# Attention visits with gathered values and sums, finer feed-forward portions and other buffer counts, in a two-layer transformer kernel on eight cores

## The chip, the cores and the metric

The kernel runs on the 8 cores of one Trainium2 chip, each core on two of the 16 sequences, with no exchange between cores. The time is that of the slowest core, in microseconds (us). TensorE is called PE, VectorE DVE, ScalarE ACT, GpSimd POOL, and SyncE SP; SP's queue issues most DMAs.

## The reference

Two layers on x [16, 2048, 1024], each y = x + LN(f(LN(x))) twice:

```
x = x + LN(attn0(LN(x)))      # one head, Q, K, V = X@W + b, softmax(tril(QK')/32), rows times V's column sums
x = x + LN(ffn0(LN(x)))       # r = sigmoid(xr@Wr'), k = relu(xk@Wk')^2, out = r * (k@Wv')
x = x + LN(attn1(LN(x)))      # 16 heads of 64: softmax(QK'/8) V, then gelu, @Wpost, plus its input
x = x + LN(ffn1(LN(x)))       # h = silu(x@Wg') * (x@Wu'), h@Wd', hidden width 3072, int32 weights / 127
```

The change concerns the last two lines.

## The kernel before, in words

A core walks its 4096 rows in 8 groups G of 512 tokens (four of each sequence). Phase A1 does layer 0's attention, A2 its feed-forward and the second layer's queries, keys and values (written to memory), and phase B the second layer's attention and feed-forward.

**Attention in phase B** (`att`) is a generator over 64 jobs J = 8 G + pc: a job is one group of 512 queries and one pair of heads, against all 2048 keys in NT = 16 tiles of 128. For a tile, `scores` (L1169) makes two matmuls, one per head, in the upper and lower 64 rows of the array (L1178, L1180), into one of two PSUM pairs (`n % 2`); ACT turns the 128x1024 result into probabilities by one exponential (the helper's line L95) into one of four buffers c_pt. `weigh` (L1187) multiplies them with the values (L1196, two matmuls of 64 columns wide, summed over the job in bank p_t), `add_up` (L1200) sums them with ones (L1203, four matmuls of 32 columns wide and 256 long, into p_n). One visit, that is one `next` of the generator, makes the scores of two tiles and then weighs and sums the two tiles of the visit before. After a job's last tile `finish` (L1209) has DVE copy the sums and values out of PSUM (L1213, L1214; the latter is what PE waits for before the next job's first values), take reciprocals (L1220, two), spread them with eight copies (L1228) and multiply (L1235) into c_a. `finish` also issues the load of job J + NK's queries, keys and values (`load_job`, L1103), with NK = 3 sets of buffers.

**Feed-forward** (`ffn`, L1460) is a second generator. For G it makes, for group G - 2, the down projection (`down`, L1427, 48 matmuls per row tile), and for group G - 1 the GELU on ACT (`gelu`), the output projection (`w_post`, L1322, 16 matmuls per row tile, then DVE, POOL and ACT for two layer norms, a store, a transposing DMA into c_h and the load of a later c_x), and gate and up (`gate_up`, L1379 and L1391: 24 chunks of 8 + 8 matmuls; ACT makes a tanh of gate's bank, DVE multiplies twice). It yields after every 8 matmuls, and says what they cost (8 U, U = 0.22 us).

**The order of the work** is fixed when the program is built. `run` (L1492) walks the feed-forward generator and calls attention visits so that the share of visits done keeps up with the share of cost:

```
while da < n_att and da * cf <= df * ca:
    next(att)
```

with n_att = 64 visits a group. The GELU yields -48 U, which holds visits back for 48 matmuls; those left over at the group's end are made without feed-forward between them. Work of other engines is put off with `B.after(us, fn)` and called when the planner's own clock (`B.tick`) has come so far, or when a token is needed (`B.until`). Each engine does its instructions in the order in which they were issued; a wait holds everything behind it in its queue.

**The start of attention.** In A2's last group, one visit is made, and then five after each of the eight query/key projections (`qk`, 16 matmuls, L760). `run` makes visits alone until 64 are done, and after the 48th (L1503) `start` (L1128) makes every engine wait for all work issued so far, a barrier, and then loads the weights: c_wp and c_wd from POOL's queue, converted from wider types, and c_x, c_wg and c_wu from SP's. Then come groups 1 to 9, with attention beside groups 1 to 7.

Of the kernel before, what the change touches and what calls it, by code (L numbers as in the profile page):

```python
# [17 lines left out]
NT = 16  # L18
# [102 lines left out]
class Norm:  # L121
# [3 lines left out]
    RING = 8  # L125

    def __init__(self, B, name, eps):
        self.B, self.eps = B, eps
        self.t = B.sb(name, 18 * self.RING, F32)
        self.done = [None] * self.RING  # L130
        self.n = 0
# [498 lines left out]
class PhaseA2:  # L630
# [379 lines left out]
    def run(self, left, PB):  # L1010
# [5 lines left out]
        for G in range(8):  # L1016
# [16 lines left out]
            if G == 7:  # L1033
# [21 lines left out]
class PhaseB:  # L1055


    NK = 3
    NW = 3

    def __init__(self, B, W, SCR):
# [6 lines left out]
        self.pvs = B.sb("c_pvs", TG, F32)  # L1068
        self.rows = B.sb("c_rows", 256, F32)
        aa0 = B.sb("c_a0", DC * TG, BF16)  # L1070
# [5 lines left out]
        self.pt = [B.sb(f"c_pt{i}", 1024, BF16) for i in range(4)]  # L1076
# [4 lines left out]
        self.h3 = B.sb("c_h3", DC * TG, BF16)  # L1081
        self.aa = [aa0, B.sb("c_a1", DC * TG, BF16)]
# [7 lines left out]
        self.pop = Norm(B, "c_pop", EPS)  # L1090
        self.pre = Norm(B, "c_pre", EPS)
        self.pof = Norm(B, "c_pof", SILU_EPS)
# [62 lines left out]
    def att(self):  # L1155
# [7 lines left out]
        p_o, p_l = B.p_t[:].bitcast(F32), B.p_n[:]  # L1163
        ps_free = [list(B.pair_left[0]), list(B.pair_left[1])]
        pt_free = [None] * 4
        st = dict(ev=None, sums=None)
        prev = []

        def scores(J, tc):  # L1169
# [12 lines left out]
            ACT.wait(t, pt_free[n % 4], B.until(B.negm_tok, s))  # L1182
            te = B.act(self.pt[n % 4][:], bank, AF.Exp, bias=B.negm[:, s * 8 + pc: s * 8 + pc + 1])
            ps_free[b] = [te]
            return J, tc, n % 4, te

        def weigh(J, tc, k, te):  # L1187
# [5 lines left out]
            PE.wait(te)  # L1193
            fl = dict(start=(tc == 0), stop=(tc == NT - 1), skip_group_check=True)
            for hd in range(2):
                nc.tensor.matmul(p_o[hd * 64:(hd + 1) * 64, :], v_[:, tc * 128 + hd * 64: tc * 128 + (hd + 1) * 64],  # L1196
                                 p[:, hd * 512:(hd + 1) * 512], tile_position=(0, hd * 64), **fl)
            pt_free[k] = fl, p

        def add_up(J, tc, k, te):  # L1200
            fl, p = pt_free[k]
            for qd in range(4):
                ins = nc.tensor.matmul(p_l[qd * 32:(qd + 1) * 32, 0:256], B.ones[:, 0:32],  # L1203
                                       p[:, qd * 256:(qd + 1) * 256], tile_position=(0, qd * 32), **fl)
            pt_free[k] = PE.inc(ins)
            if tc == NT - 1:
                finish(J, pt_free[k])

        def finish(J, t_pe):  # L1209
            G, pc = divmod(J, 8)  # L1210
            self.job_pe[J] = t_pe
            DVE.wait(t_pe, B.until(self.a_tok, divmod(J - 1, 8)) if J else None)
            t_s = DVE.inc(v.tensor_copy(self.rows[:], p_l[:, 0:256]))  # L1213
            t_cp = st["ev"] = DVE.inc(v.tensor_copy(self.pvs[:], p_o))  # L1214
            self.load_job(J + NK)

            def piece(q4):
                DVE.wait(t_s)
                part = self.rows[:, q4 * 128:(q4 + 1) * 128]
                DVE.inc(v.reciprocal(part, part))  # L1220
# [10 lines left out]
            def last():  # L1231
                DVE.wait(DVE.tok())
                if G >= 2:
                    DVE.wait(self.wpo_pe[G - 2])
                self.a_tok[(G, pc)] = DVE.inc(v.tensor_tensor(  # L1235
                    self.aa[G % 2][:, pc * TG:(pc + 1) * TG], self.pvs[:], self.sums[:], op=ALU.mult))

            for k2 in range(2):
                B.after(2.5 + 2.0 * k2, lambda k2=k2: piece(k2))
                B.after(6.5 + 2.0 * k2, lambda k2=k2: place(k2))  # L1240
            B.after(10.5, last)
# [360 lines left out]
```

How the kernel before makes its waits and increments, by code:

```python
    def wait(self, *toks):  # L38
        for t in toks:
            if t is None:
                continue
            src, val = t
            if val > self.seen.get(src.name, 0):
                self.e.wait_ge(src.sem, val)
                self.seen[src.name] = val
# [1 line left out]
    def inc(self, ins):  # L47
        ins.then_inc(self.sem, 1)
        self.n += 1
        return (self, self.n)
# [1 line left out]
    def dma(self, ins):  # L52
        ins.then_inc(self.sem, 16)
        self.n += 16
        return (self, self.n)
```

## Time and profile before

| | us |
|---|---|
| three runs | 3330.82, 3331.06, 3332.09 (median 3331.06) |
| span of the profiled execution, slowest core | 3332.5 |
| spans of the eight cores | 3320.1 to 3332.5 |
| PE busy (matmuls) | 3087.7 (93%) |
| ACT busy | 1853.7 (56%) |
| DVE busy | 1565.9 (47%) |
| POOL busy | 668.8 (20%) |
| mean granted PE clock | 0.973 |

A run's time and the span of its profile differ by little; the profiled execution has no time of its own beside its span, which is 1.4 us above the median. Phase B's first scores begin at 1245.5 us; the barrier of `start` ends at 1373.3, the first gate matmul begins at 1506.2, and from about 1671 on the groups repeat every 244.4 us until 2894.

A row of a view by time gives start, duration, engine, line, operation, what is written and read, and how many instructions were merged; in square brackets stands how long the engine had been idle and what ended it. A matmul's duration includes its way through the array, so successive ones overlap, and the distance between starts tells what one costs. PE is the matmuls, PEld the weight loads.

### The profile page before, as it was taken

The numbers are of one execution on the slowest core, as the hardware profiler recorded it, in microseconds if no ns is written. First come the engines' busy times: TensorE is split into PE (matmuls) and PEld (weight loads), VectorE is DVE, ScalarE is ACT, GpSimd is POOL, SyncE is SP. The second block draws the span as 40 slices with busy tenths as digits, with TensorE's granted clock in tenths as the row PEclk, the third lists the DMA queues.
The fourth block names the chain that finished last, engine by engine and source line by source line (L and its number), as shares of the span: only waits on it lengthen the run. The fifth ranks groups of instructions, "written<-read, shape, count | busy, mean of one in ns | idle before, by whom it ended". The sixth has DMA issues, their size and how long they took to land.

```text
span 3332.5 us, 54668 instructions; the slowest of 8 cores (3320.1 to 3332.5 us)
## 1 busy us (share of the span) xinstructions
PE 3087.7 (93%) x19462; PEld 1214.9 (36%) x19462; DVE 1565.9 (47%) x2808; ACT 1853.7 (56%) x1948; POOL 668.8 (20%) x1157
## 2 busy tenths in 40 slices
PE   6899997999999998779999999999999999999988
PEld 3444443444444432213333333333333333333333
DVE  3455576655665533343444344344354354354332
ACT  2344433333333337876676676776776776776521
POOL 1244435322233220020030030030030030030111
PEclk9899998999999999979999999999999999999999
DMA  7344648343454431664444344344344353253242
GB/s 165 111 144 138 171 108 192 99 120 106 116 133 111 105 106 63 140 148 139 134 121 137 123 124 138 119 136 133 112 146 128 113 157 126 98 163 118 78 146 93
DMA packets 226906, 421.44 MB, mean 126 GB/s; under 512 B 84048, under 2 KB 108624, under 8 KB 225488
## 3 DMA queue, kind: packets, MB, share of 16 engines
q1 hardware_dynamic: 213936, 378.10, 35.9%
q0 software_dynamic: 12704, 39.85, 7.8%
q8 instruction: 161, 2.64, 0.3%
q14 instruction: 105, 0.86, 0.1%
HBM read 357.06 MB, written 104.86 MB: 139 GB/s over the span
## 4 chain that ended last, share of the span: by engine, by line
PE 73%; DVE 8%; ACT 7%; issue 5%; DMA 4%; POOL 2%; SPq 1%; DVEq 0%; ACTq 0%; POOLq 0%
PE ps L1379 11%; PE ps L1391 10%; PE ps L767 9%; PE ps L1427 8%; PE p_t L1196 7%; PE ps L760 6%; PE ps L1178 6%; ACT c_pt L95 4%; PE p_n L1203 4%; PE ps L523 3%; PE ps L366 2%; PE ps L1322 2%; PE p_n L464 2%; DMA c_v<-s_v 1%; DMA r_xa<-s_x 1%
## 5 line engine op out<-in xcount | busy, mean ns | idle before, releaser
L95 ACT ACTIVATE c_pt<-ps,negm 128x1024 bf16<-128x1024 f32 x1024 | 1075.1, 1115 | 225.8 <-PE ps L1180 224.4
L1178 PE MATMUL ps<-c_q,c_k 64*128 64x512 bf16 x1024 | 330.4, 386 | 94.9 <-ACT c_pt L95 79.2
L1379 PE MATMUL ps<-c_h,c_wg 128*128 128x512 bf16 x1536 | 367.5, 382 | 14.1 <-DMA c_h<-c_h 14.1
L1391 PE MATMUL ps<-c_h,c_wu 128*128 128x512 bf16 x1536 | 365.5, 381 | 0.0
L1427 PE MATMUL ps<-c_wd,c_hh 128*128 128x512 bf16 x1536 | 353.0, 383 | 6.8 <-DVE c_o L1328 4.6
L1180 PE MATMUL ps<-c_q,c_k 64*128 64x512 bf16 x1024 | 332.7, 388 | 0.0
L1196 PE MATMUL p_t<-c_pt,c_v 128*64 128x512 bf16 x2048 | 323.2, 396 | 2.2 <-DVE c_pvs L1214 1.9
L1385 DVE SCALAR_TENSOR_TENSOR c_th<-c_th,ps 128x512 f32<-128x512 f32 x192 | 132.1, 688 | 391.9 <-ACT c_th L95 391.9
L151 POOL TENSOR_SCALAR c_pof<-c_pof 128x1 f32<-128x1 f32 x32 | 6.6, 206 | 1358.4 <-DVE c_pof L144 1358.4
L95 ACT ACTIVATE c_th<-ps 128x512 f32<-128x512 f32 x192 | 114.7, 597 | 280.5 <-PE ps L1379 264.0
L1397 DVE TENSOR_TENSOR c_hh<-c_th,ps 128x512 bf16<-128x512 f32 x192 | 130.9, 682 | 211.7 <-PE ps L1391 207.2
L1427 PEld LDWEIGHTS ps<-c_wd,c_hh 128*128 128x128 bf16 x1536 | 142.9, 98 | 189.7 <-issue 34.1
L1379 PEld LDWEIGHTS ps<-c_h,c_wg 128*128 128x128 bf16 x1536 | 138.2, 98 | 199.9 <-issue 57.4
L1203 PE MATMUL p_n<-c_pt,ones 128*32 128x256 bf16 x4096 | 208.6, 281 | 0.0
L1391 PEld LDWEIGHTS ps<-c_h,c_wu 128*128 128x128 bf16 x1536 | 139.1, 98 | 179.1 <-issue 31.7
L1228 DVE COPY c_sums<-c_rows 32x256 f32<-32x256 f32 x512 | 177.2, 346 | 25.6 <-DVE c_th L1385 0.5
L1178 PEld LDWEIGHTS ps<-c_q,c_k 64*128 64x128 bf16 x1024 | 66.0, 94 | 327.7 <-issue 327.4
L1196 PEld LDWEIGHTS p_t<-c_pt,c_v 128*64 128x64 bf16 x2048 | 72.7, 108 | 200.1 <-issue 200.1
L1203 PEld LDWEIGHTS p_n<-c_pt,ones 128*32 128x32 bf16 x4096 | 62.3, 95 | 215.0 <-issue 215.0
L209 PE MATMUL p_t<-ident,r_h 128*128 128x128 bf16 x768 | 63.4, 230 | 81.3 <-ACT r_h L95 28.1
L141 DVE BATCH_NORM_STATS2 c_pof<-c_o 128x6 f32<-128x512 f32 x32 | 22.2, 694 | 233.4 <-ACT c_o L95 233.4
L767 PE MATMUL ps<-b_wv,b_h 128*128 128x512 bf16 x512 | 125.1, 409 | 1.9 <-DVE b_h L217 1.9
(208 smaller groups left out, 4366.0 us busy)
## 6 DMA issues: line engine op xcount, KB each, us to landing
c_wg<-s_wg SPq DMA_DIRECT2D x192, 256.0 KB, 2.8
c_wu<-s_wu SPq DMA_DIRECT2D x192, 256.0 KB, 3.1
s_x<-r_xt SPq DMA_DIRECT2D x64, 512.0 KB, 3.9
c_k<-s_k SPq DMA_DIRECT2D x64, 512.0 KB, 4.6
c_v<-s_v SPq DMA_DIRECT2D x64, 512.0 KB, 5.5
r_xa<-x SPq DMA_DIRECT2D x32, 512.0 KB, 5.4
r_xt<-x SPq DMA_DIRECT2D x32, 512.0 KB, 4.0
r_xa<-s_x SPq DMA_DIRECT2D x32, 512.0 KB, 5.0
```

What stands on the lines that cost most here:

```text
L95: return self.ACT.inc(self.nc.scalar.activation(*a, **k))
L760: ins = nc.tensor.matmul(out, w[:, dc * D + oc * 128: dc * D + (oc + 1) * 128], act[:, dc * TG:(dc + 1) * TG], start=(dc == 0), stop=(dc = ...
L767: ins = nc.tensor.matmul(out, act[:, dc * TG + ti * 128: dc * TG + (ti + 1) * 128], w[:, dc * D + half * 512: dc * D + (half + 1) * 512], ...
L1178: nc.tensor.matmul(bank[:, 0:512], k_[0:64, tc * 128:(tc + 1) * 128], q_[0:64, :], start=True, stop=True, tile_position=(0, 0))
L1180: t = PE.inc(nc.tensor.matmul(bank[:, 512:1024], k_[64:128, tc * 128:(tc + 1) * 128], q_[64:128, :], start=True, stop=True, tile_position= ...
L1196: nc.tensor.matmul(p_o[hd * 64:(hd + 1) * 64, :], v_[:, tc * 128 + hd * 64: tc * 128 + (hd + 1) * 64], p[:, hd * 512:(hd + 1) * 512], tile ...
L1203: ins = nc.tensor.matmul(p_l[qd * 32:(qd + 1) * 32, 0:256], B.ones[:, 0:32], p[:, qd * 256:(qd + 1) * 256], tile_position=(0, qd * 32), **fl)
L1228: DVE.inc(v.tensor_copy(self.sums[hd * 64 + r * 32: hd * 64 + r * 32 + 32, half * 256:(half + 1) * 256], src))
L1379: ins = nc.tensor.matmul(pA, self.wg[j][:, dc * 128:(dc + 1) * 128], self.h3[:, dc * TG:(dc + 1) * TG], start=(dc == 0), stop=(dc == DC - 1))
L1385: t1 = B.DVE.inc(nc.vector.scalar_tensor_tensor(th[:], th[:], 1.0, pA, op0=ALU.add, op1=ALU.mult))
L1391: ins = nc.tensor.matmul(pB, self.wu[j][:, dc * 128:(dc + 1) * 128], self.h3[:, dc * TG:(dc + 1) * TG], start=(dc == 0), stop=(dc == DC - 1))
L1427: ins = nc.tensor.matmul(bank, self.hh[:, hc * TG + ti * 128: hc * TG + (ti + 1) * 128], wd[:, k * D + half * 512: k * D + (half + 1) * 51 ...
```

## The change

A visit is now a third of a unit of eight tiles (half a job). Each unit makes four pairs of scores; after the first pair it gathers the eight tiles of the unit before: all values (16 matmuls), then all sums (32 matmuls). The first visit of a unit holds two pairs and the gather, the other two one pair each. There are ten probability buffers instead of four (spread over freed places) and two sets of key/value buffers instead of three. The two copies out of PSUM go: reciprocals and the product read PSUM. A group has 48 visits instead of 64, four instead of five follow each query/key projection, and the barrier stands after 36 visits. The feed-forward yields after four matmuls instead of eight. The rings of three layer norms have four places instead of eight.

```diff
-                    PB.steps(5)
+                    PB.steps(4)
...
-    NK = 3
+    NK = 2
     NW = 3
+    NP = 10
...
-        self.pvs = B.sb("c_pvs", TG, F32)
...
-        self.pt = [B.sb(f"c_pt{i}", 1024, BF16) for i in range(4)]
+        pt += [B.sb(f"c_pt{i}", 1024, BF16) for i in range(1, 9)]
...
-            ACT.wait(t, pt_free[n % 4], B.until(B.negm_tok, s))
+            ACT.wait(t, pt_free[n % NP], B.until(B.negm_tok, s))
...
+        def gather(J, tiles):
+
             jk = J % NK
-            p = self.pt[k]
             v_ = self.vb[jk]
-            if tc == 0:
+            if tiles[0][0] == 0:
                 PE.wait(st["ev"], B.pn_left, B.pt_left)
+            for tc, k, te in tiles:
+                PE.wait(te)
+                fl = dict(start=(tc == 0), stop=(tc == NT - 1), skip_group_check=True)
+                for hd in range(2):
+                    nc.tensor.matmul(p_o[hd * 64:(hd + 1) * 64, :],
+                                     v_[:, tc * 128 + hd * 64: tc * 128 + (hd + 1) * 64],
+                                     self.pt[k][:, hd * 512:(hd + 1) * 512], tile_position=(0, hd * 64), **fl)
+            for tc, k, te in tiles:
+                fl = dict(start=(tc == 0), stop=(tc == NT - 1), skip_group_check=True)
+                for qd in range(4):
+                    ins = nc.tensor.matmul(p_l[qd * 32:(qd + 1) * 32, 0:256], B.ones[:, 0:32],
+                                           self.pt[k][:, qd * 256:(qd + 1) * 256], tile_position=(0, qd * 32), **fl)
+                pt_free[k] = PE.inc(ins)
+            if tiles[-1][0] == NT - 1:
                 finish(J, pt_free[k])
+            B.tick(3.1)
 
         def finish(J, t_pe):
             G, pc = divmod(J, 8)
             self.job_pe[J] = t_pe
-            DVE.wait(t_pe, B.until(self.a_tok, divmod(J - 1, 8)) if J else None)
-            t_s = DVE.inc(v.tensor_copy(self.rows[:], p_l[:, 0:256]))
-            t_cp = st["ev"] = DVE.inc(v.tensor_copy(self.pvs[:], p_o))
             self.load_job(J + NK)
 
             def piece(q4):
-                DVE.wait(t_s)
-                part = self.rows[:, q4 * 128:(q4 + 1) * 128]
-                DVE.inc(v.reciprocal(part, part))
+                DVE.wait(t_pe)
+                DVE.inc(v.reciprocal(self.rows[:, q4 * 128:(q4 + 1) * 128], p_l[:, q4 * 128:(q4 + 1) * 128]))
...
-                self.a_tok[(G, pc)] = DVE.inc(v.tensor_tensor(
-                    self.aa[G % 2][:, pc * TG:(pc + 1) * TG], self.pvs[:], self.sums[:], op=ALU.mult))
+                st["ev"] = self.a_tok[(G, pc)] = DVE.inc(v.tensor_tensor(
+                    self.aa[G % 2][:, pc * TG:(pc + 1) * TG], p_o, self.sums[:], op=ALU.mult))
...
+        prev = None
+        for u in range(128):
+            J, half = divmod(u, 2)
+            tiles = []
+            for k in range(4):
+                tiles += [scores(J, 8 * half + 2 * k), scores(J, 8 * half + 2 * k + 1)]
+                B.tick(0.6)
+                if k == 0:
+                    if prev:
+                        if prev[1][0][0] == 0:
+                            B.until(self.a_tok, divmod(prev[0] - 1, 8)) if prev[0] else None
+                        gather(*prev)
+                else:
+                    yield u
+            prev = (J, tiles)
+        gather(*prev)
+        yield 128
...
             for dc in range(DC):
                 ins = nc.tensor.matmul(pA, self.wg[j][:, dc * 128:(dc + 1) * 128], self.h3[:, dc * TG:(dc + 1) * TG],
                                        start=(dc == 0), stop=(dc == DC - 1))
+                if dc == 3:
+                    B.tick(4 * U)
+                    yield 4 * U
...
-                if hc % 8 == 7 and hc < HC - 1:
-                    B.tick(8 * U)
-                    yield 8 * U
+                if hc % 4 == 3 and hc < HC - 1:
+                    B.tick(4 * U)
+                    yield 4 * U
...
-            if self.n_att == 48:
+            if self.n_att == 36:
...
-            n_att = 64 if G < 8 else (1 if G == 8 else 0)
+            n_att = 48 if G < 8 else (1 if G == 8 else 0)
```

The output projection and the up half of `gate_up` yield after four matmuls in the same way.

## Rows read from the trace of the kernel before

**Rows 1.** Stretches: length, busy us (instructions) by engine, granted clock, DMA share, GB/s

```profile
core 3: us, PE busy (x) PEld busy (x) DVE busy (x) ACT busy (x) POOL busy (x), PEclk, DMA share, GB/s
...
1245.50:1373.30 127.80, 105.88 (x903) 35.26 (x902) 50.02 (x94) 99.47 (x97) 1.06 (x2) 1.00 0.20 66
...
1373.30:1419.60 46.30, 26.95 (x256) 7.84 (x256) 11.33 (x26) 32.50 (x32) 4.22 (x7) 0.88 0.98 202
...
1419.60:1506.20 86.60, 60.11 (x432) 17.05 (x433) 36.00 (x71) 67.54 (x64) 17.60 (x28) 0.80 0.62 149
...
1916.00:2160.40 244.40, 237.45 (x1665) 82.70 (x1666) 106.08 (x196) 175.71 (x183) 31.32 (x44) 1.00 0.40 130
```

**Rows 2.** PE in order of time, beside gate and up of one group, and a long run of the next

```profile
2104.56 0.39 PE L1178 MATMUL ps<-c_q,c_k 64*128 64x512 bf16 x1
...
2104.79 0.38 PE L1178 MATMUL ps<-c_q,c_k 64*128 64x512 bf16 x1
...
2105.10 0.62 PE L1196 MATMUL p_t<-c_pt,c_v 128*64 128x512 bf16 x4
...
2105.65 0.40 PE L1203 MATMUL p_n<-c_pt,ones 128*32 128x256 bf16 x8
...
2105.99 1.90 PE L1379 MATMUL ps<-c_h,c_wg 128*128 128x512 bf16 x8
...
2107.82 0.39 PE L1178 MATMUL ps<-c_q,c_k 64*128 64x512 bf16 x1
...
2404.80 12.26 PE L1427 MATMUL ps<-c_wd,c_hh 128*128 128x512 bf16 x56
```

**Rows 3.** PE's waits from 2160.4 to 2404.9, and a costly group of the page

```profile
PE ps L1178 <- ACT c_pt L95: 5.0, 9, 1.3
...
PE ps L1379 <- DMA c_h<-c_h: 0.5, 1, 0.5
...
L1385 DVE SCALAR_TENSOR_TENSOR c_th<-c_th,ps 128x512 f32<-128x512 f32 x192 | 132.1, 688 | 391.9 <-ACT c_th L95 391.9
```

**Rows 4.** ACT alone with attention, and scores followed by their exponentials

```profile
1379.41 13.17 ACT L95 ACTIVATE c_pt<-ps,negm 128x1024 bf16<-128x1024 f32 x13
...
2242.49 0.39 PE L1178 MATMUL ps<-c_q,c_k 64*128 64x512 bf16 x1
...
2243.01 2.13 ACT L95 ACTIVATE c_pt<-ps,negm 128x1024 bf16<-128x1024 f32 x2
```

**Rows 5.** Stretches as in rows 1, in one output and down projection

```profile
2196.60:2200.00 3.40, 1.47 (x9) 0.47 (x9) 3.34 (x4) 3.40 (x4) 1.66 (x1) 1.00 0.79 224
...
2200.00:2203.40 3.40, 3.40 (x18) 0.98 (x15) 2.08 (x7) 2.60 (x3) 2.56 (x4) 0.50 0.66 257
```

**Rows 6.** DVE after a job's end

```profile
1423.36 1.75 DVE L1220 RECIPROCAL c_rows<-c_rows 128x128 f32<-128x128 f32 x2
...
1425.21 2.57 DVE L1228 COPY c_sums<-c_rows 32x256 f32<-32x256 f32 x8
```

**Rows 7.** PE before and after one query/key projection

```profile
1259.37 0.37 PE L1178 MATMUL ps<-c_q,c_k 64*128 64x512 bf16 x1 [0.57 <-ACT c_pt L95]
...
1264.14 0.39 PE L1178 MATMUL ps<-c_q,c_k 64*128 64x512 bf16 x1
```

**Rows 8.** PE at half clock, values of two tiles

```profile
1426.10 1.06 PE L1196 MATMUL p_t<-c_pt,c_v 128*64 128x512 bf16 x4
```

**Rows 9.** The chain of waits, PE in order of time, and the down weights by tile

```profile
1380.49 38.91 DMA c_v<-s_v
...
1419.65 0.58 PE L1178 MATMUL ps<-c_q,c_k 64*128 64x512 bf16 x1 [12.34 <-DMA c_v<-s_v]
...
L1141 POOL DMA_DIRECT2D c_wd<-f_wd x6: 548/564/588, 1374.9 to 1377.5; - x6
...
DMA to landing us min/median/max: 33.2/50.3/66.6
```

**Rows 10.** Weight loads by line and form, 1500 to 3100: busy us, mean ns

```profile
L1196 PEld LDWEIGHTS p_t<-c_pt,c_v 128*64 128x64 bf16 x1672 | 58.8, 108 | 168.3 <-issue 168.3
...
L1203 PEld LDWEIGHTS p_n<-c_pt,ones 128*32 128x32 bf16 x3344 | 50.8, 95 | 172.4 <-issue 172.4
```

More of the change, by code:

```diff
@@ L1067, in __init__ @@
         self.sums = B.sb("c_sums", TG, F32)
-        self.pvs = B.sb("c_pvs", TG, F32)
         self.rows = B.sb("c_rows", 256, F32)
+        pt = [B.sb("c_pt0", 1024, BF16)]
+        self.pop = Norm(B, "c_pop", EPS, 4)
+        self.pre = Norm(B, "c_pre", EPS, 4)
+        self.pof = Norm(B, "c_pof", SILU_EPS, 4)
+        B.off = B.w0 + 24 * KB
         aa0 = B.sb("c_a0", DC * TG, BF16)
@@ L1163, in att @@
         p_o, p_l = B.p_t[:].bitcast(F32), B.p_n[:]
+        NP = self.NP
         ps_free = [list(B.pair_left[0]), list(B.pair_left[1])]
-        pt_free = [None] * 4
-        st = dict(ev=None, sums=None)
-        prev = []
+        pt_free = [None] * NP
+        st = dict(ev=None)
         def scores(J, tc):
@@ L1234, in last @@
                     DVE.wait(self.wpo_pe[G - 2])
-                self.a_tok[(G, pc)] = DVE.inc(v.tensor_tensor(
-                    self.aa[G % 2][:, pc * TG:(pc + 1) * TG], self.pvs[:], self.sums[:], op=ALU.mult))
+                st["ev"] = self.a_tok[(G, pc)] = DVE.inc(v.tensor_tensor(
+                    self.aa[G % 2][:, pc * TG:(pc + 1) * TG], p_o, self.sums[:], op=ALU.mult))
             for k2 in range(2):
-                B.after(2.5 + 2.0 * k2, lambda k2=k2: piece(k2))
-                B.after(6.5 + 2.0 * k2, lambda k2=k2: place(k2))
-            B.after(10.5, last)
-        for J in range(64):
-            for k in range(NT // 2):
-                cur = [scores(J, 2 * k), scores(J, 2 * k + 1)]
-                for part in (weigh, add_up):
-                    for a in prev:
-                        part(*a)
-                prev = cur
-                B.tick(1.5)
-                yield (J, k)
-        for part in (weigh, add_up):
-            for a in prev:
-                part(*a)
-        B.tick(1.0)
-        yield (64, 0)
+                B.after(0.3 + 1.8 * k2, lambda k2=k2: piece(k2))
+                B.after(4.0 + 1.8 * k2, lambda k2=k2: place(k2))
+            B.after(7.6, last)
+        prev = None
[15 more added lines that the diff above has]
+        yield 128
     def gelu(self, G):
@@ L1456, in down @@
                 B.after(1.2, stat)
-            B.tick(8 * U)
-            yield 8 * U
+            B.tick(4 * U)
+            yield 4 * U
     def ffn(self, G):
@@ L1477, in ffn @@
             for k, c in enumerate(self.down(G - 2, 2)):
-                if k == 3 and G <= 8:
+                if k == 7 and G <= 8:
                     self.again(4 * (G - 1) + 3)
```

47 lines of the change are left out of this document (18 added, 29 removed).

## The prediction

> **What bounds the kernel now.** Eight cores do the same work; the profile is of the slowest, with a span of 3332.5 us, 1.4 us above the median of the three runs (3331.06 us). I work against the span and take 1.4 us off at the end; a measurement of this kernel can tell about 0.2% (6.7 us) from no change.
>
> First the table of busy time by stretch [rows 1]. In a steady group (feed-forward of one group of 512 tokens beside attention of the next) PE is busy 237 of 244.4 us and ACT 176: PE sets the pace. Beside the query/key projections and in the attention alone after them (1245.5 to 1373.3) ACT sets it, and from 1373.3 to 1419.6 the DMA engines are full.
>
> Then PE in order of time over one visit [rows 2]. A matmul of a long run takes (12.26 - 0.38) / 55 = 0.216 us. A visit (two tiles of scores, two older ones weighed and summed) shows: first to second score 0.23, second score to values 0.31, values 0.55, sums 0.34, and eight feed-forward matmuls 1.83 us to the next scores. At 0.216 per 512 columns (0.108 per 256) each change of matmul kind leaves 0.09 to 0.12 us in which nothing streams. The visit costs 3.26 - 8 x 0.216 = 1.53 us, of which four such changes are 0.43.
>
> Last the waits: in the group from 2160.4 only nine on ACT, 5.0 us, and one of 0.5 us on the transposed activations [rows 3].
>
> **The steady groups.** Four old visits become one unit of three: eight tiles, 9 changes of kind in place of 16. The unit: four pairs of scores, each with its way out, 4 x 0.54 = 2.16; eight tiles of values in one run 8 x 0.216 + 0.12 = 1.85; their sums 8 x 0.108 + 0.12 = 0.98, or 1.07 if every further round keeps the 0.12 of the one in the trace (0.34 - 0.22), I take 1.05; three ways out of the feed-forward 0.30. Together 5.36 against 4 x 1.53 = 6.12: 0.76 us a unit, 16 units a group, **12.2 us a group**. Values in a long run could stay at 0.24 a tile (0.55 - 0.31): that bounds it at about 10; sums at 0.98 at 13. The Trainium skill (TensorEngine Tiling (Array Packing), Key Properties) says that changing the tiling mode drains the engine; by that rule, the gaps agree.
>
> Against it stand waits. ACT needs 1.00 us per exponential ((13.17 - 2.13) / 11), starts 0.52 after its scores, and the two score banks let PE run two tiles ahead [rows 4]. Between pairs there are now 12 or 16 matmuls (3.23 or 4.1 us) where there were 8 or 16 (3.26 or 5.0): the short gap is as before, the slack shorter, so I add 1.0 to the waits of 5.0. The visits held back by the negative cost at the GELU come at the group's end without feed-forward between them: four before (about 2.1 of the 5.0), now one unit. There the pairs follow at ACT's pace, 8.3 us where PE needs 5.05, plus 0.5 at the next pair: 3.8, so 1.7 more. In that stretch PE streams four matmuls' time in 4.4 us; the trace has such a stretch (1.47 us busy of 3.4) and half clock straight after it [rows 5]: 1.1 on average. The portion before the gate is covered by 1.0 us less attention: 0.9 on the wait of 0.5. Together 4.7; **net -7.5 us a group**, six groups, -45. Group 1 only has its gate and up part, 31 visits or 10.3 units: -7.8, +2.8 at its end: -5. Portions of four matmuls add no instruction; they only let a visit fall in mid-chunk. When the visit falls four matmuls before a gate chunk's end, its tanh (shorter than an exponential) waits for two exponentials: 2.5 + 1.0, and DVE's product 0.7 [rows 3], done 4.2 us after the visit's first score. The next gate chunk begins 12 matmuls on, after a visit with a gather (3.2 + 3.9): nothing.
>
> **DVE.** The two copies out of PSUM go and the product reads PSUM itself, so PE may overwrite it only after two reciprocals, eight copies and that product: 1.75 + 2.57 us [rows 6] and some 0.7, 5.0 us. The next first gather comes a unit later (8 us at least): nothing; its cover is that unit. DVE is at 43%. What the reciprocals cost from PSUM is not in the trace; between 0.9 and twice that, it is off the path.
>
> **The lead-in** (first scores 1245.5 to the first gate matmul at 1506.2) is where it costs.
> *Gathers beside ACT.* When PE only feeds ACT, the values and sums of two tiles (0.9 us) hide under two exponentials. A gather of eight takes 0.31 + 1.85 + 1.05 = 3.2 us behind the last free bank; ACT's next exponential starts at 3.73, its last ended at 1.83: 1.9 us idle per unit. Before the barrier (96 tiles in both) there are 11 gathers, two of them straight after a projection, at 1.4: 20 us. Against that, scores follow a projection without values and sums between: from 1259.37 + 1.83 to 1264.14 + 0.52 [rows 7] ACT idles 3.46, now 2.1 to 2.6, so eight gaps fall from 29 to 21 with their small parts. With norm matmuls behind a gather (2) and the shorter attention-only end: **+13 us**.
> *The clock there.* In each unit scores alone run for 4.5 to 6 us at 0.23 us per 1.0 us, sparser than the stretch of rows 5, after which half clock follows. A gather at half clock (values take 1.06 there, 0.62 at full clock [rows 2, 8]) is nearly twice as long, all of it ACT's idle time. I take 2.0 us lost in a gather or projection, four times beside the eight projections and once in the unit alone: +10; bounds 0 and 25. It is the least known term.
> *Two key/value buffers.* At the barrier three jobs are behind the weight loads. Job 8's data was issued 6 us after 1373.3 and needed 38.9 us; PE waited 12.3 us for it [rows 9]. With two buffers it is job 7's that is issued there, and job 7 starts 46.3 us after the barrier, where job 8 did. Its 16 tiles take 20 us, 25 with cold gathers. Job 8's load is issued only some 5 us after job 7's start; the last casting load (1377.5) landed after 66.6 us, 71 after the barrier, so it lands about 70. Job 8 starts 69 to 73 after the barrier in place of 46.3: **+25**. In steady groups a load has a unit and a half of 14 us against 5: nothing.
> *Up to the gate.* 14 tiles in place of 12 ahead of the GELU, two gathers in them and three later, with PE partly at half clock; fewer visits between the output projections (5 for 7) give 3.5 back. ACT, busy 67.5 of 86.6 us there [rows 1], sets this stretch: 7 + 3 + 4 - 4 = +10 (bounds 3, 20).
> Sum +13 +10 +25 +10 = +58 (bounds +40, +78).
>
> **Sum.** 58 - 5 - 45 = +8: 3332.5 + 8 - 1.4 = **3339 us**. Steady gain between 30 and 80, lead-in between 40 and 78.
>
> **Rivals.**
> *A, as summed,* 3339 (3322 to 3358): 0.37.
> *B, faster: the waits of the steady groups don't grow.* Place: bank waits of the scores. For it: the short gap is no shorter, ACT is 76% busy. Then 81 us come off against 58: 3308. It decides once waits grow by under 2.3 us a group ((81 - 58 - 6.7) / 7) where I say 4.7. 0.25.
> *E, the clock holds in the lead-in:* for it, the first 127.8 us ran at full clock though ACT set the pace [rows 1]; against it, [rows 5]. It takes off 10 there, 4 at job 7 and 4 before the gate: 3321. 0.20.
> *C, the waits grow by 12 us a group,* eating the whole saving, because ACT's 1.24 us activations in the output projections now meet shorter slack: 3339 + 7 x 7.3 = 3390. For it: a wait of 1.3 us followed by half clock is there already. 0.13.
> *D, long runs expose the weight loads.* Each pair of values would pay 0.108, each round of sums 0.095 [rows 10] less what the rounds already show. In one unit 6 x 0.11 + 7 x 0.08 = 1.2 us, over 106 units 128: 3467, and the change would not do what it says. In the trace the second pair of values starts 0.24 after the first, so most is hidden: 0.05. The Trainium skill (TensorE: Matmul & The Clock Gate, What overlaps and what doesn't) states that a weight load overlaps matmuls only if its row group differs; values and sums share theirs. The 0.24 disagrees.
>
> **Numbers.** Faster by over 0.2% (under 3324.4): 0.21 of B, 0.12 of E, 0.02 of A: 0.35. Within: 0.04 + 0.07 + 0.11 = 0.22. Slower: 0.43. Range: from B with most of its gain, 3292, to C nearly whole, 3384; D and the ends are left out.
>
> **What would show it.** Steady group: 244.4 us becomes about 237; sixteen values in a run 1.85 us, 32 sums 1.05. Waits on ACT 7 to 9 us a group. First scores to the load of the weights 127.8 becomes about 150; wait for job 7's keys and values over 20 us; first gate matmul 50 to 60 us later after the first scores than now (261). Half clock inside gathers before 1400. Wrong if groups take under 234 or over 242, if the gate starts less than 40 us later, or if sums run slower than 0.13 a tile.

## The result, and the profile after

The changed kernel is slower: its undisturbed runs took 3379.5 and 3382.7 us against 3330.8 to 3332.1 before, a ratio of 1.0151 [1.0134 to 1.0168]. Two of the four runs fell into the chip's slower state and are left out, as is what the profiled execution of experiment 5 shows from 2553 us on. The forecast of 3339 us (3292 to 3384) had the sign and held the time, though close to its upper end: of the added 49 us it foresaw 8. By two of the signs that it had set itself it was wrong in the steady groups: they gained 16.7 us where it said 30 to 80, and take 242.9 us on average, where over 242 was to count against it.

The profiled execution after has a span of 3381.7 us (3332.5 before), on core 1; mean granted clock 0.954 (before 0.973); PE is busy 3039.2 us (before 3087.7), so PE does less and the kernel takes longer. The stretches, as in [rows 1], are: first scores to the barrier, barrier to shortly after the start of job 7, from there to the first gate matmul, and two steady groups.

```profile
core 1: us, PE busy (x) PEld busy (x) DVE busy (x) ACT busy (x) POOL busy (x), PEclk, DMA share, GB/s
1239.15:1399.70 160.55, 112.93 (x867) 44.45 (x866) 45.41 (x84) 99.59 (x97) 1.28 (x2) 0.85 0.18 52
1399.70:1447.50 47.80, 20.05 (x144) 7.45 (x146) 4.74 (x11) 18.53 (x18) 4.22 (x7) 0.61 1.00 205
1447.50:1570.90 123.40, 71.14 (x561) 27.65 (x558) 36.76 (x76) 81.86 (x78) 17.36 (x28) 0.75 0.43 104
...
2219.00:2461.90 242.90, 230.41 (x1667) 92.86 (x1665) 96.44 (x180) 175.97 (x183) 30.67 (x44) 0.98 0.41 131
1974.70:2219.00 244.30, 231.91 (x1667) 93.30 (x1666) 96.47 (x180) 176.07 (x183) 30.67 (x44) 0.97 0.42 130
```

ACT's work before the barrier is the same as before (99.5 us), but it is spread over 160.5 us where it was 127.8: ACT stood idle 33 us more, and the clock, 1.00 there before, is 0.85. The first gate matmul comes 331.7 us after the first scores (before 260.7). A steady group lasts 240.9 to 244.3 us (before 244.4).

| Part, us | predicted | measured |
|---|---|---|
| first scores to the first gate matmul | +58 | +71.0 |
| group 1 | -5 | -4.4 |
| groups 2 to 7 | -45 | -12.3 |
| end, and a start of phase B 6.4 earlier on this core | 0 | -5.1 |
| span | +8 | +49.2 |

One whole unit beside gate and up, as in [rows 2]:

```profile
2081.28 0.39 PE L1179 MATMUL ps<-c_q,c_k 64*128 64x512 bf16 x1
...
2088.28 1.92 PE L1198 MATMUL p_t<-c_pt,c_v 128*64 128x512 bf16 x16
2090.13 1.06 PE L1204 MATMUL p_n<-c_pt,ones 128*32 128x256 bf16 x32
2091.12 0.39 PE L1179 MATMUL ps<-c_q,c_k 64*128 64x512 bf16 x1
...
2095.22 0.39 PE L1179 MATMUL ps<-c_q,c_k 64*128 64x512 bf16 x1
```

Sixteen values take 1.85 us (2088.28 to 2090.13), 32 sums 0.99; the unit of eight tiles and 40 feed-forward matmuls takes 13.94 us (2081.28 to 2095.22), of which 40 x 0.216 are feed-forward, leaving 5.30 where I summed 5.36. So PE's own saving is there. What ate it stands in the waits, here over groups 2 to 7, of after (1731.7 to 3172.8) and (second) of before (1671.4 to 3124.8):

```profile
PE ps L1179 <- ACT c_pt L95: 53.5, 76, 2.7
PE ps L1383 <- DVE c_th L1392: 19.2, 48, 0.7
PE ps L1398 <- DVE c_hh L1407: 2.9, 18, 0.2
```

```profile
PE ps L1178 <- ACT c_pt L95: 34.4, 62, 1.3
PE ps L1379 <- DMA c_h<-c_h: 3.0, 6, 0.8
```

Over these six groups waits for exponentials grew by 19.1 us, 22.1 us of waits for DVE's hand-over of the feed-forward's banks are new (group 1 has 1.6 more), and 3.0 us of waits for the transposed activations went. In all PE stood idle 76.1 us where it had been 38.1, and was busy 1365.0 us where it had been 1415.3: of the 50.3 us saved 12.3 remain. The third item is the clock, and it lies inside the busy time: PE's clock was halved for 51.2 us where it had been for 10.2, which costs half the difference at most, 20.5. Without it the busy time would have fallen by some 71 us, 11.8 a group.

| One group, us | before | after |
|---|---|---|
| length | 244.5 | 242.9 |
| PE busy | 238.9 | 230.4 |
| lost inside that to half clock | 1.7 | 5.1 |
| PE busy, at full clock | 237.2 | 225.3 |
| PE idle | 5.6 | 12.5 |

### The profile page after: what moved, and what is told of

Read it like the earlier page. It is cut to its first block, busy times and chain, and to the rows that moved or that the text cites. A ratio compares the mean times of both kernels' runs of the same rounds, so it can differ in the third digit from the quotient of the medians.

```text
span 3381.7 us, 54469 instructions; the slowest of 8 cores (3370.2 to 3381.7 us)
## 1 busy us (share of the span) xinstructions
PE 3039.2 (90%) x19462; PEld 1300.7 (38%) x19462; DVE 1491.5 (44%) x2680; ACT 1855.2 (55%) x1948; POOL 665.2 (20%) x1157
## 4 chain that ended last, share of the span: by engine, by line
PE 66%; DVE 11%; issue 9%; ACT 7%; DMA 4%; POOL 2%; SPq 0%; DVEq 0%; ACTq 0%; POOLq 0%
PE ps L765 9%; PE ps L1383 8%; PE ps L1437 8%; PE ps L1398 7%; PE p_t L1198 7%; PE ps L758 6%; PE ps L1179 6%; ACT c_pt L95 4%; PE p_n L1204 3%; PE ps L521 3%; PE ps L364 2%; DVE c_sums L1226 2%; PE ps L1323 2%; DMA c_v<-s_v 2%; PE p_n L462 2%
## 5 line engine op out<-in xcount | busy, mean ns | idle before, releaser
L1179 PE MATMUL ps<-c_q,c_k 64*128 64x512 bf16 x1024 | 337.0, 393 | 163.8 <-ACT c_pt L95 136.5
L1383 PE MATMUL ps<-c_h,c_wg 128*128 128x512 bf16 x1536 | 375.9, 382 | 37.7 <-DVE c_th L1392 20.8
L1398 PE MATMUL ps<-c_h,c_wu 128*128 128x512 bf16 x1536 | 372.8, 380 | 3.1 <-DVE c_hh L1407 3.0
L1181 PE MATMUL ps<-c_q,c_k 64*128 64x512 bf16 x1024 | 340.3, 396 | 0.0
L1198 PE MATMUL p_t<-c_pt,c_v 128*64 128x512 bf16 x2048 | 271.7, 412 | 7.0 <-DVE c_a L1233 7.0
L1218 DVE RECIPROCAL c_rows<-p_n 128x128 f32<-128x128 f32 x128 | 113.5, 926 | 348.7 <-PE p_n L1204 346.2
L1226 DVE COPY c_sums<-c_rows 32x256 f32<-32x256 f32 x512 | 165.3, 323 | 25.7 <-DVE c_rows L1218 0.5
L1198 PEld LDWEIGHTS p_t<-c_pt,c_v 128*64 128x64 bf16 x2048 | 113.7, 117 | 151.9 <-issue 84.2
L1204 PE MATMUL p_n<-c_pt,ones 128*32 128x256 bf16 x4096 | 138.0, 277 | 0.0
L1323 PE MATMUL ps<-c_wp,c_a 128*128 128x512 bf16 x512 | 129.2, 406 | 1.1 <-ACT c_o L95 1.1
```

The source lines that it names most:

```text
L1179: nc.tensor.matmul(bank[:, 0:512], k_[0:64, tc * 128:(tc + 1) * 128], q_[0:64, :], start=True, stop=True, tile_position=(0, 0))
L1181: t = PE.inc(nc.tensor.matmul(bank[:, 512:1024], k_[64:128, tc * 128:(tc + 1) * 128], q_[64:128, :], start=True, stop=True, tile_position= ...
L1226: DVE.inc(v.tensor_copy(self.sums[hd * 64 + r * 32: hd * 64 + r * 32 + 32, half * 256:(half + 1) * 256], src))
L1323: ins = nc.tensor.matmul(bank, self.aa[G % 2][:, fc * TG + ti * 128: fc * TG + (ti + 1) * 128], self.wp[:, fc * D + half * 512: fc * D + ( ...
L1383: ins = nc.tensor.matmul(pA, self.wg[j][:, dc * 128:(dc + 1) * 128], self.h3[:, dc * TG:(dc + 1) * TG], start=(dc == 0), stop=(dc == DC - 1))
L1398: ins = nc.tensor.matmul(pB, self.wu[j][:, dc * 128:(dc + 1) * 128], self.h3[:, dc * TG:(dc + 1) * TG], start=(dc == 0), stop=(dc == DC - 1))
```

## The experiments

All were run against the kernel of before, whose median beside them was 3331 to 3336 us, with three rounds unless a figure says it is of one profiled execution. Below, "gate" is the time from the first scores to the first gate matmul, and "barrier" that to the barrier of `start`: 260.7 and 127.8 before, 331.7 and 160.5 after.

**1 to 3. The lead-in: a later barrier, smaller gathers, both.** The change's barrier comes after 36 visits; the first kernel moves it by one, so that job 7's keys and values are asked for ahead of the weights.

```diff
-            if self.n_att == 36:
+            if self.n_att == 37:
```

The second makes the gathers of jobs 0 to 7 two tiles large, one after each pair of scores, as before the change.

```diff
-                if k == 0:
+                if k == 0 or u < 16:
                     if prev:
...
                         gather(*prev)
+                if u < 16:
+                    prev = (J, new)
```

> The changed kernel with the barrier after 37 visits instead of 36, so that job 7's queries, keys and values are asked for ahead of the weight loads. My theory (two parts: gathers beside ScalarE, and a load caught behind the weights): PE's wait of 20.1 us for job 7 goes, job 8 waits some 10 us in return, the stretch from first scores to first gate matmul shrinks from 331.7 us by 10 to 15; time about 3367 us. Rival (the missing buffer makes the whole lengthening of the lead-in, 71 us): it shrinks by 45 us or more, time about 3335 us. Second rival (the loads are hidden behind something later): no change, 3380 us.

> The changed kernel, but in jobs 0 to 7 values and sums of two tiles follow each pair of scores, as before the change; eight-tile gathers only from job 8 on. My theory: ScalarE's idle time per eight tiles (1.9 us, and the half clock that follows) goes, so the stretch from first scores to the barrier falls from 160.5 us back to 128 to 132, job 7 still waits for its load (about 27 us), the gate begins some 290 us after the first scores; time about 3340 us. Rival (the buffers alone): that stretch stays over 150 us and the time over 3370 us.

> Both: small gathers in jobs 0 to 7 and the barrier after 37 visits. My theory: the lead-in comes within 15 us of the kernel before (260.7 us from first scores to gate), and what the groups gain (17 us together by the two traces) is left: 3320 to 3330 us. Rival (a third cause in the lead-in, such as the product that reads PSUM and holds PE up): the gate stays more than 30 us later than before, time over 3345 us.

Measured: 3374.3 to 3383.3 us, 1.0134 [1.0116 to 1.0151]; 3381.6 to 3383.8 us, 1.0142 [1.0126 to 1.0157]; 3373.5 to 3375.8 us, 1.0116 [1.0100 to 1.0133]. The later barrier brought the gate from 331.7 to 322.3, a small gain that I carry no further: job 7's wait of 20.1 us goes, and one of 12.8 us for job 8 comes. The smaller gathers were a miss: barrier at 161.2, as in the changed kernel, and the gate at 329.9. So was the third kernel: with both, the gate stands at 314.8, 54 us later than before, as the rival of a third cause had it. The second kernel's waits before the barrier say why; the same view of the changed kernel follows, and then one of the second's waits.

```profile
PE p_t L1198 <- DVE c_a L1233: 19.8, 4, 5.4
PE ps L1179 <- ACT c_pt L95: 18.4, 38, 1.7
PE p_t L1198 <- DVE b_nx L979: 5.4, 1, 5.4
```

```profile
PE ps L1179 <- ACT c_pt L95: 40.6, 56, 1.7
PE p_t L1198 <- DVE c_a L1233: 4.8, 3, 1.8
```

```profile
1274.43 1.06 PE L1198 MATMUL p_t<-c_pt,c_v 128*64 128x512 bf16 x4 [5.41 <-DVE c_a L1233]
```

With the gathers small, a new job's first values come one pair of scores after the old job's last, and DVE's product is still reading the old values out of PSUM: five waits of 4.4 to 5.4 us at a job's end (the fifth is the one put down to b_nx), the 5.0 us of my DVE paragraph. One cost had been taken away and the one behind it became bare.

**4. Two key/value buffers alone.** The kernel of before with `NK = 2`; four more probability buffers are laid into the freed place, and no instruction uses them.

```diff
-    NK = 3
+    NK = 2
```

> The kernel before with two sets of key/value buffers instead of three (their room goes to probability buffers that are used in turn). My theory: job 7 is caught behind the weight loads and job 8 after it; job 8 starts some 20 to 25 us later, groups 1 to 7 stay at 244.5 us; time about 3353 us. Rival (loads hidden): 3331 us.

Measured: 3358.8 us, 1.0071 [1.0056 to 1.0086]; barrier 127.8, unchanged; gate 284.3, so +23.6. PE's waits from the barrier to the gate, before (above) and with two buffers (below):

```profile
PE ps L1178 <- ACT c_pt L95: 26.4, 29, 7.5
PE ps L1178 <- DMA c_v<-s_v: 12.3, 1, 12.3
```

```profile
PE ps L1178 <- DMA c_v<-s_v: 36.0, 2, 30.8
PE ps L1178 <- ACT c_pt L95: 26.1, 30, 7.5
```

The wait for keys and values grows by 23.7 us and is the whole loss. Steady groups stay at 244.4 us.

**5. Small gathers and the copies out of PSUM.** Experiment 2, and in jobs 0 to 7 DVE again copies values and sums out of PSUM before it works on them (the values' copy lies in the tenth probability buffer, which is free then).

```diff
+            if J < 8:
...
+                t_pe = DVE.inc(v.tensor_copy(self.rows[:], p_l[:, 0:256]))
+                st["ev"] = DVE.inc(v.tensor_copy(pvs, p_o))
```

> As e2 (values and sums of two tiles after each pair of scores in jobs 0 to 7), and in these jobs DVE copies sums and values out of PSUM first, as the kernel before did. In e2 PE waited 4 to 5 us at each job's first values for the product that reads PSUM, and the stretch to the barrier stayed at 161 us. My theory now: two causes hide each other there, the gather beside ScalarE and the product's hold on PSUM. With both away the stretch from first scores to the barrier is 128 to 132 us; job 7 still waits for its load; first gate matmul 285 to 290 us after the first scores, time about 3338 us. Rival (something else in the changed code, such as the smaller visits' number): the stretch stays over 150 us.

Measured: 1.0058 [1.0033 to 1.0084], fastest run 3347.9 us. In the profiled execution the barrier is at 129.4 (all of it at full clock) and the gate at 295.8. So of the 33 us before the barrier, 31 come from the two parts together: gathers of eight tiles beside an ACT that sets the pace, and the missing copies. Small gathers alone give nothing back (experiment 2); the copies alone were not tried.

**6 to 8. The steady groups: portion size, placement.** These and the rest write c_h3 by a plain DMA, which leaves out the transposition of the normalised activations; the first says what that costs. The second has the feed-forward in portions of eight matmuls. The third:

```diff
+            if 2 <= G <= 8:
+                cf -= 48 * U
```

> The changed kernel with one thing left out: the normalised activations of the second half are written to c_h3 by a plain DMA of the same bytes, not by the transposing one, so they stand there untransposed. It is the base for the three kernels beside it, which leave the same out. Every engine issues the same instructions, so both theories expect the changed kernel's groups again (241 to 245 us, a ratio of 1.013 to 1.016). If groups fall by over 5 us, the transposing DMA was itself a part of the loss.

> The kernel beside it (plain DMA to c_h3), with the feed-forward in portions of eight matmuls again as before the change. Theory (the steady loss lies in waits for ACT's exponentials, because a visit of four steps gives ACT work only every 15 us, and small portions soften it): the waits grow and a group takes 246 us or more. Rival (the small portions bring nothing, or their switches between tile shapes and whole matmuls cost what they save): 240 to 243 us a group.

> The kernel beside it (plain DMA to c_h3), with the attention portions of a group shared out over a feed-forward cost smaller by 48 matmuls' worth: the 48 calls of a group are denser early and the group's last portions stand without attention instead of in a run of five visits with no feed-forward between them. Theory (the group's end, where PE waits for ACT 0.6 us a tile and the clock then halves for some 7 us, is a main part of the missing 5 us): groups fall from 243 to 238 to 240. Rival (waits only move): within 1 us of the base.

Measured: the base takes 3382.8 us, 1.0153 [1.0138 to 1.0168], gate 329.7, groups 241.4 to 244.1: the DMA's form costs nothing that shows. Portions of eight: groups of 241.9 to 242.3, fastest run 3381.0 us. The theory, 246 or more, fell. From the gate to 3300 us its waits for exponentials are

```profile
PE ps L1179 <- ACT c_pt L95: 65.4, 91, 2.7
```

and it has none for c_th. Against the base in the same stretch, 23.4 us of DVE waits go, those for ACT grow by 11, those for the transposed activations by 6, and half clock by 13 us, which costs 6: the sum is about nought. So portions of four only exchange one wait for others. Spread visits: 1.0197 [1.0177 to 1.0217], groups of 244.0 to 245.4, worse by 2 where 4 were expected off. Its waits in one group:

```profile
PE ps L1179 <- ACT c_pt L95: 7.2, 6, 5.0
PE ps L1384 <- DMA c_h<-c_h: 4.7, 1, 4.7
```

The waits at the group's end did go (3.8 us a group in the changed kernel, none here). But all 7.2 us that are left stand beside the output and down projections, 5.0 of them in one, and before the first gate matmul PE now waits 4.7 us for the transposed activations, with half clock after it:

```profile
2304.43 1.86 PE L1384 MATMUL ps<-c_h,c_wg 128*128 128x512 bf16 x4 [4.65 <-DMA c_h<-c_h]
```

**9. The gather alone.** The kernel of before with two key/value buffers, eight probability buffers and four tiles a gather; scores two tiles a portion and the copies kept. As in the changed kernel the feed-forward stands in portions of four.

```diff
-                cur = [scores(J, 2 * k), scores(J, 2 * k + 1)]
-                for part in (weigh, add_up):
-                    for a in prev:
-                        part(*a)
-                prev = cur
+                cur += [scores(J, 2 * k), scores(J, 2 * k + 1)]
+                if k % 2 == 0:
+                    for part in (weigh, add_up):
+                        for a in prev:
+                            part(*a)
+                else:
+                    prev, cur = cur, []
```

> The kernel of before with the plain DMA to c_h3, two key/value buffers, eight probability buffers, and values and sums of four tiles gathered in one visit, but scores still two tiles a portion as before, and copies out of PSUM kept: one part of the change alone. If the gathers alone carry the saving (theory: 12 us of PE a group, with waits that grow less because ACT gets its scores at a steadier pace), groups take 237 to 240 us against 244.5 before. Rival (any gather of four tiles brings the same waits as the change): 242 to 244. Up to the first gate portion: 284 us from the first scores, as with two buffers alone, or some us more for the larger gathers.

Measured: 1.0058 [1.0037 to 1.0080], 3347.1 us; barrier 150.0, gate 297.6; groups 240.5 to 243.5. The rival held: gathers of four give nearly the same groups as the change's gathers of eight. In the group read, PE is busy 235.6 us, 6.8 of it lost to 13.6 us at half clock, so it saves 8.4 of the 11.9 us of the table above, and waits 7.8 for ACT. And they cost 22 us before the barrier, though every second pair of scores has no gather behind it.

**10, 11. The down weights later.** The six loads of c_wd leave `start` and are issued one after each eighth of the first group's attention:

```diff
+                    if G == 1 and da % 8 == 0 and da <= 48:
+                        self.load_wd(da // 8 - 1)
```

so on the kernel of before with two buffers and gathers of four tiles from job 8 on (experiment 11, with portions of eight again); on experiment 5 (experiment 10) after every sixth of the 48 visits.

> The changed kernel with gathers of two tiles and copies out of PSUM in the first eight jobs (as one kernel before it), and the six loads of the down weights c_wd no longer issued at the start of the second half's feed-forward but one after each eighth of the first group's attention; plain DMA to c_h3. It leaves out the transposition of the normalised activations. Theory (two key/value buffers cost what they do because the reloads of c_k and c_v stand behind the weight loads): the waits for c_v after the barrier go, the first gate portion comes 15 to 25 us sooner than 296 us after the first scores, and the kernel takes 3325 to 3335 us. Rival (the reloads are late by the missing buffer itself, whatever else the DMA rings move): the gate at 290 us or later, 3345 us or more.

> The kernel of before with two key/value buffers, eight probability buffers, gathers of four tiles from the ninth job on (two tiles before), and the loads of c_wd spread over the first group's attention as in the kernel beside it; plain DMA to c_h3. It leaves out the transposition of the normalised activations. Theory (gathers save 2 to 3 us a group, and the cost of two buffers is in the weight loads' way): the gate 260 to 268 us after the first scores, groups of 241 to 242.5 us, 3318 to 3328 us in all, less than before. Rival (the buffer costs its 24 us anyway): the gate at 280 us or later, 3338 us or more.

Measured: 1.0065 [1.0043 to 1.0086] and 1.0104 [1.0083 to 1.0125], gates at 295.7 and 294.1: both misses. Experiment 11's groups are a third: 243.0 to 244.5 us, where 241 to 242.5 were expected. Barrier to gate in the first, then the same stretch of experiment 5:

```profile
PE ps L1402 <- DMA c_h<-c_h: 26.1, 1, 26.1
PE ps L1185 <- DMA c_v<-s_v: 17.5, 1, 17.5
```

```profile
PE ps L1182 <- DMA c_v<-s_v: 33.7, 2, 27.7
```

```profile
1384.96 28.71 DMA c_v<-s_v
...
1522.93 21.21 DMA c_h<-c_h
```

The wait for keys and values fell by 16.2 us, so the weight loads were in their way; but now the activations that open the gate waited 26.1 us: their DMA, 3.05 us long in experiment 4, took 21.2, with the DMA engines 0.99 busy from 1515 to 1545. The trace says when the loads were really issued:

```profile
1379.59 0.56 POOL L1149 DMA_DIRECT2D c_wd<-f_wd  x1
...
1490.06 0.64 POOL L1149 DMA_DIRECT2D c_wd<-f_wd  x1 [0.15 <-issue]
...
1511.51 2.23 POOL L1149 DMA_DIRECT2D c_wd<-f_wd  x4 [0.15 <-issue]
```

They were spread in the order of the program, but in POOL's queue they stand behind its work for the output projections, and four of the six went out together just ahead of the transfer that PE waits for next. The first still went out at the barrier. So these two kernels show that the loads delay what is issued with them, and not what evenly spread loads would cost. With c_wp's 2 MB, one c_wd load of 1 MB and the loads of c_x, c_wg and c_wu at the barrier, c_v still took 28.7 us.

**12. Half of the exponentials.**

```diff
-            te = B.act(self.pt[n % NP][:], bank, AF.Exp, ...)
+            te = B.act(self.pt[n % NP][:, 0:512], bank[:, 0:512], AF.Exp, ...)
```

> The changed kernel with exponentials of the first head of each pair alone (512 of 1024 columns a tile); values and sums of both heads read that half, so PE issues the same matmuls. It leaves out half of the exponentials and, by the plain DMA to c_h3, the transposition of the normalised activations. Theory (a group kept 1.6 of its 12 us of saved PE time because PE waits for the exponentials, 8.8 us, and its clock falls in those stretches, 10.2 us at half clock costing 5.1): the waits for c_pt go, the half clock goes with them, and a group takes 229 to 232 us. Rival (the waits and the half clock come from the feed-forward's own hand-overs, or PE's time goes elsewhere): 238 us or more.

Measured: groups of 230.8 to 233.3 us, 3279 to 3284 us in all, 0.9845 [0.9827 to 0.9862]. One group, by stretch and by waits:

```profile
core 2: us, PE busy (x) PEld busy (x) DVE busy (x) ACT busy (x) POOL busy (x), PEclk, DMA share, GB/s
2625.05:2858.38 233.33, 228.66 (x1666) 92.41 (x1665) 98.61 (x180) 123.14 (x183) 30.63 (x44) 0.98 0.43 136
```

```profile
PE ps L1179 <- ACT c_pt L95: 4.6, 5, 3.2
```

With an exponential of 0.68 us in place of 1.11, a group comes down by 10.8 us on average, from 242.9 to 232.1, with PE's instructions unchanged; waits for c_th vanish although the portions are still of four matmuls, and PE's idle time in the group read is 4.7 us (12.5 in the changed kernel). That is the upper edge of what the theory gave, and far from the rival's 238. The half clock, which by the theory was to go with the waits, only fell from 8.5 to 6.1 us a group on average. The waits that ate the saving are ACT's, those on DVE included, since the tanh that DVE waits for stands behind two exponentials. What remains, 4.6 us, has other grounds: its longest, 3.2 us, is in the output projections. Before the barrier this kernel needs 131.6 us, with gathers of eight and without the copies, 3.8 us more than the kernel of before, at a granted clock of 0.94. How much of the kernel of before's 127.8 us, and of its groups' 5.6 us of idle time, half exponentials would take off was not tried, so this says what ACT's time is worth in the changed kernel, not what the gathers cost when ACT is quick.

## Why the prediction came out as it did

- **The unit, 12.2 us a group.** Right: 11.8 over groups 2 to 7. Sixteen values 1.85 as written, sums 0.99 where I took 1.05 and bounded at 0.98. Rival D (weight loads exposed) has nothing: loads of 0.117 us each run beside values at 1.85 / 16 = 0.116. The Trainium skill (TensorE: Matmul & The Clock Gate, What overlaps and what doesn't) states that a weight load overlaps matmuls only if its row group differs; here the row group is the same, and as in the kernel before, this trace disagrees.
- **Waits for ACT, +2.7 a group** (1.0 for the shorter slack, 1.7 at the group's end). Nearly right: 19.1 over six groups is 3.2, of which 1.5 stand beside the output and down projections and 1.7 at the group's end. The longest wait of every group is among the former:

```profile
2244.78 1.24 ACT L95 ACTIVATE c_o<-c_x,ab 128x1024 f32<-128x1024 f32 x1 [2.59 <-POOL c_x L1344]
...
2247.17 0.37 PE L1179 MATMUL ps<-c_q,c_k 64*128 64x512 bf16 x1 [2.73 <-ACT c_pt L95]
```

  ACT stood idle 2.59 us for POOL's part of a layer norm, with two exponentials whose scores were ready behind that activation in its queue. The longest wait before, 1.31 us, comes in the same way. This is the order of ACT's queue and not its pace, and it stays in experiment 12, at 3.2 us. Rival B, that the waits do not grow, is out.
- **Waits before the gate, +0.9 a group on 0.5.** They went: 3.0 us over six groups before, none after.
- **"The next gate chunk begins 12 matmuls on, after a visit with a gather: nothing."** This step failed. I worked out the right delay (tanh behind two exponentials, then DVE's product) and then placed the next chunk wrongly. In the trace the pair of scores falls four matmuls before a gate chunk's end, and after it come only four more of gate and eight of up, with no visit between:

```profile
2355.85 0.39 PE L1179 MATMUL ps<-c_q,c_k 64*128 64x512 bf16 x1
2356.34 2.12 ACT L95 ACTIVATE c_pt<-ps,negm 128x1024 bf16<-128x1024 f32 x2 [0.90 <-PE ps L1181]
2356.39 1.04 PE L1383 MATMUL ps<-c_h,c_wg 128*128 128x512 bf16 x4
2357.26 1.89 PE L1398 MATMUL ps<-c_h,c_wu 128*128 128x512 bf16 x8
2358.35 0.60 ACT L95 ACTIVATE c_th<-ps 128x512 f32<-128x512 f32 x1
2359.05 0.69 DVE L1392 SCALAR_TENSOR_TENSOR c_th<-c_th,ps 128x512 f32<-128x512 f32 x1 [3.13 <-ACT c_th L95]
2359.88 1.02 PE L1383 MATMUL ps<-c_h,c_wg 128*128 128x512 bf16 x4 [0.73 <-DVE c_th L1392]
```

  Gate's last four end at 2357.3, tanh starts at 2358.35 behind both exponentials, DVE ends at 2359.74, PE waited 0.73. That, with its smaller kin, is 22.1 us over six groups, 3.7 each, where I had 0. Experiments 7 and 12 show it is the portion size and ACT's queue together.
- **The clock, 1.1 a group.** Too small: 20.5 over six groups, 3.4 each. The place was right in part: of the 41.0 us more at half clock 23.9 stand at the group's end and 17.1 beside the output projections, behind the wait of 2.73 us above. At the group's end the scores follow at ACT's pace, and then comes a gather at half clock:

```profile
2194.87 0.37 PE L1179 MATMUL ps<-c_q,c_k 64*128 64x512 bf16 x1 [1.15 <-ACT c_pt L95]
...
2196.88 0.37 PE L1179 MATMUL ps<-c_q,c_k 64*128 64x512 bf16 x1 [0.61 <-ACT c_pt L95]
...
2198.42 1.89 PE L1437 MATMUL ps<-c_wd,c_hh 128*128 128x512 bf16 x4
...
2201.21 3.25 PE L1198 MATMUL p_t<-c_pt,c_v 128*64 128x512 bf16 x16
```

  Four feed-forward matmuls take 1.89 us (1.04 at full clock), sixteen values 3.25. I had charged one stretch of 3.4 us, weighted; there are stretches of 3.4 to 6.8 us at the end of four of the six groups, and one of 3.4 to 6.8 beside the output projections in every group (before, one of 3.4 in three of six). Rival E, that the clock holds, has nothing for it.
- **Net a group:** -7.5 predicted, -2.1 measured. The 5.4 between them are 3.7 for the DVE hand-over, 2.3 for the clock, 0.5 for ACT and 0.4 for the unit, less 1.4 for the waits before the gate. Rival C had the waits grow by 12, because of ACT's 1.24 us activations in the output projections; PE's idle time and the clock together grew by 9.8 (38.0 and 20.5 over six), so its size was nearest to what happened, and its place is where the wait of 2.73 us stands, but the largest new item, the hand-over in gate and up, was in no rival.
- **Group 1, -5.** Measured -4.4, in part by luck: PE's busy time fell by 6.4 us and not by 7.8, and the 2.8 us charged for the group's end did not come (PE never waits for an exponential there), while 1.6 us of hand-overs did.
- **Lead-in before the barrier, +13 and +10.** Measured 32.8. The mechanism is right in that experiment 5 takes 31 of it away; it is the gathers and the missing copies together, and the size was short: half clock before the barrier was some 49 us (granted clock 0.85 over 160.5 us), as here,

```profile
1251.15 0.37 PE L1179 MATMUL ps<-c_q,c_k 64*128 64x512 bf16 x1 [0.61 <-ACT c_pt L95]
...
1251.47 3.51 PE L1198 MATMUL p_t<-c_pt,c_v 128*64 128x512 bf16 x16
```

  sixteen values in 3.44 us where 1.85 was summed (1251.47 to 1254.91), not now and then but in many gathers. This was the term I had called least known; what is over the other term's 13, 20 us, lay inside its bounds of 0 and 25.
- **Two key/value buffers, +25.** Right: 23.6 alone. In the changed kernel the parts do not simply add: there PE waits 20.1 and then 3.7 us for c_v, 11.4 more than before and not 23.7: the slower attention of job 6 ends 24.5 us after the barrier (17.7 in experiment 4), and job 7's load took 36.7 us (41.0 there).
- **DVE's product reads PSUM, "nothing; its cover is that unit".** Right while the unit is there: 4.8 us of small waits before the barrier. Experiment 2 took the cover away, and it cost 25 us. Reciprocals that read PSUM are no slower: 0.93 us in the median, 0.94 before.
- **Up to the gate, +10.** With the buffers' +25 this was to be 35 after the barrier, and 38.2 was measured. By the waits there, exponentials took 16.1 us more (42.5 against 26.4), c_v 11.4, the transposed activations 5.8 (10.9 against 5.1), and half clock rose from 47 to 99 us, part of it under those waits.

The sum's error is thus 13 in the lead-in and 33 in the steady groups, less 5 from where this core began and ended.

**What stays open.** Whether a version with three key/value buffers and gathers of four would beat the kernel of before was not tried. None of the twelve beats it except the one that leaves half of the exponentials out, and the kernel of before was not run with half of them. The copies out of PSUM alone were not tried, nor weight loads that go out evenly, nor an order of ACT's queue without the exponentials behind the activation that waits for POOL. Experiment 8 took the waits at the group's end away, but moved others; why the wait beside the output projections grew to 5.0 us there is not isolated.

## What to carry to other kernels

Batching an operation to save switches on the bound engine also batches the work of the engine behind it. Before counting the saving, follow the second engine's queue through one unit: what stands behind its burst (here the tanh), who needs that next, and how many of its own instructions the first engine has until then. Count them in the emitted order, not by a rule of thumb. And where the second engine already sets the pace (here before the barrier), the second stands idle through a longer burst on the first, and the clock falls on top; make the batch small there and large only where the first engine is the bound. When a suspected cost is removed and nothing comes back, look for the one it had been covering, as with the copies out of PSUM here. And when a load is moved in the program, read from the trace when it was issued: here it stood in POOL's queue behind other work, and four loads went out at once.

## What had not been expected of the hardware

- A PE that only feeds ACT (a tile's scores of 0.23 us per 1.0 us) was granted half clock in and around the gathers that follow: some 49 us before the barrier at gathers of eight (granted clock 0.85), 39 us at gathers of four (0.87), none at gathers of two with copies (1.00). With gathers of two and without copies, where waits of about 5 us stand at the jobs' ends, it was 31 us (0.90).
- At the barrier 8 MB of converting weight loads and 3 MB of plain ones go out ahead of a 512 KB load of values: it landed after 36.7 us (38.9 before), when the last of the converting ones was still 25 us from landing. With 3 MB of converting loads in place of 8 it landed after 28.7 us, and the three later ones of that kernel, with none beside them, after 4.6 to 4.7.
- A transfer of 256 KB that took 3.1 us (5.8 in the changed kernel) took 21.2 us with four converting loads of 1 MB issued 10 us ahead of it.
